# Four PSUM copies moved from VectorE to ScalarE, and six instead of four value and exponent buffers in attention

## The diff under test

The copies out of PSUM in the transposes of the normalise stage and in the three projections are done by ScalarE (`copy`) instead of VectorE (`tensor_copy`). In attention the rings for the value tiles and the exponents have six places instead of four.

```diff
@@ normalise: copy of each transposed tile into xnT
-                        tev = emit("v", lambda e, pa=pa, dst=dst: e.tensor_copy(
-                            out=dst, in_=pa), (ttr,))
+                        tev = emit("s", lambda e, pa=pa, dst=dst: e.copy(out=dst, in_=pa),
+                                   (ttr,))
@@ key, value and query projection: copy into kT, vst, qst (three places alike)
-                        tev = emit("v", lambda e, pa=pa, dst=dst: e.tensor_copy(
-                            out=dst, in_=pa), (tmm,))
+                        tev = emit("s", lambda e, pa=pa, dst=dst: e.copy(out=dst, in_=pa),
+                                   (tmm,))
@@ attention
-                vbuf = EB(nc.sbuf_tensor("vbuf", [128, 4 * 1024], BF16))
-                expT = EB(nc.sbuf_tensor("expT", [128, 4 * 256], BF16))
+                vbuf = EB(nc.sbuf_tensor("vbuf", [128, 6 * 1024], BF16))
+                expT = EB(nc.sbuf_tensor("expT", [128, 6 * 256], BF16))
-                vb_rd = [A_done] * 4
-                exp_rd = [A_done] * 4
+                vb_rd = [A_done] * 6
+                exp_rd = [A_done] * 6
-                            vsl = vb_ctr[0] % 4
+                            vsl = vb_ctr[0] % 6
-                            esl = tt % 4
+                            esl = tt % 6
```

More of the change, by code:

```diff
@@ L55, in build @@
              "xr0", "xr1", "gsv0", "gsv1", "gsq0", "gsq1",
-             "gv0", "gv1", "gv2", "gv3", "go",
+             "gv0", "gv1", "gv2", "gv3", "gv4", "gv5", "go",
              "sd0", "sd1", "hs0", "hs1", "qw", "sc2", "lo", "lb", "bi", "gb", "hb", "x2r")
```

## What the kernel has to compute

```python
x = x + _layernorm(attn(_layernorm(x)))      # x: (8, 4096, 1024) f32
x = x + _layernorm(ffn(_layernorm(x)))
# attn
q = x @ Wq; k = x @ Wk; v = x @ Wv           # 1024 x 1024 each, one head
scores = einsum('bsd,btd->bst', q, k)        # causal
out = einsum('bst,btv->bsv', softmax(scores / 32), v) @ Wo
# ffn: 3 residual blocks of two 1024 x 1024 4-bit linears with LoRA of rank 32,
# LayerNorm and GELU between the two
```

## Baseline

| | |
|---|---|
| time, runs of the kernel before | 5103.69 and 5212.70 us |
| the profiled execution | 5091.29 us, span 5089.5 us |
| spans of the eight cores | 5064.8 to 5089.5 us |
| busy over the span: TensorE, VectorE, ScalarE | 54%, 26%, 26% |
| 0 to 372 us, normalise and transpose | TensorE 66.89 us busy, VectorE 118.30, ScalarE 90.70 |
| 393 to 507 us, key projection | TensorE 113.05, VectorE 44.24, ScalarE 0.00 |
| 529 to 648 us, value projection | TensorE 112.96, VectorE 42.80, ScalarE 0.00 |
| 675 to 866 us, query projection | TensorE 124.55, VectorE 44.30, ScalarE 0.00 |
| 890 to 2010 us, in attention | TensorE 671.05, VectorE 256.48, ScalarE 260.88, granted clock 0.76 |

### One profiled run, no edit

How to read it: one execution, slowest core, us unless ns; L and a number is a source line. 1 busy time by engine, 2 the same in 40 slices (tenths; PEclk the granted TensorE clock), 3 DMA queues, 4 the chain that set the end, 5 groups by cost and what they waited for, 6 DMA issues and landing times.

```text
span 5089.5 us, 39346 instructions; the slowest of 8 cores (5064.8 to 5089.5 us)
## 1 busy us (share of the span) xinstructions
PE 2725.9 (54%) x12112; PEld 1135.5 (22%) x12112; DVE 1348.3 (26%) x2784; ACT 1339.0 (26%) x2401; POOL 217.7 (4%) x404
## 2 busy tenths in 40 slices
PE   1118855445657666752221565557565665556464
PEld 0003321222323333321100222222121222222121
DVE  3333322322121121122220322223222322223322
ACT  2220000222222222222220433333333433433333
POOL 0000111000101111100000000000000000000000
PEclk9999989667777877875555777777676777768677
DMA  1110222222323323322211001010101001010100
GB/s 51 46 54 18 88 72 83 81 77 78 100 84 95 95 87 100 96 80 75 74 48 22 21 9 46 13 54 13 46 21 46 21 5 49 13 54 13 46 21 29
DMA packets 129702, 270.18 MB, mean 53 GB/s; under 512 B 29718, under 2 KB 70934, under 8 KB 129500
## 3 DMA queue, kind: packets, MB, share of 16 engines
q1 hardware_dynamic: 74460, 137.62, 9.4%
q0 software_dynamic: 32000, 104.88, 6.3%
q10 hardware_dynamic: 23040, 25.18, 1.4%
HBM read 208.89 MB, written 58.72 MB: 53 GB/s over the span
## 4 chain that ended last, share of the span: by engine, by line
PE 41%; DVE 17%; ACT 17%; issue 14%; DMA 9%; DVEq 1%; SPq 1%; ACTq 0%; POOLq 0%; POOL 0%
PE PB L848 7%; PE PB L430 5%; PE PB L391 5%; DVE stp L119 4%; PE PB L778 3%; ACT L134 3%; ACT sqd L121 3%; DVE zbuf L798 2%; ACT gT L825 2%; PE PB L231 2%; PE PB L820 2%; PE PB L642 2%; ACT wT L648 2%; PE PB L493 2%; PE PB L832 2%
## 5 line engine op out<-in xcount | busy, mean ns | idle before, releaser
L778 PE MATMUL PB<-wT,hTb 128*128 128x512 bf16 x1536 | 448.0, 444 | 146.4 <-DVE zbuf L804 126.4
L848 PE MATMUL PB<-gT,wT 128*128 128x512 bf16 x1536 | 382.8, 394 | 22.1 <-ACT raT L837 22.1
L820 PE MATMUL PB<-ident,g_sb 128*128 128x128 bf16 x768 | 118.1, 293 | 467.9 <-ACT g_sb L811 329.3
L121 ACT ACTIVATE sqd<-PB 128x1024 bf16<-128x1024 f32 x160 | 162.4, 1015 | 718.5 <-DVE stp L119 550.4
L865 DVE TENSOR_TENSOR hTf<-PB,hTf 128x512 f32<-128x512 f32 x192 | 132.7, 691 | 794.3 <-PE PB L860 794.3
L391 PE MATMUL PB<-qbuf,kT 128*128 128x256 bf16 x2176 | 306.7, 290 | 31.1 <-DMA qbuf<-qTs 31.1
L119 DVE TENSOR_REDUCE stp<-PB 128x1 f32<-128x1024 f32 x160 | 195.2, 1220 | 370.0 <-PE PB L791 257.7
L430 PE MATMUL PB<-vbuf,expT 128*128 128x512 bf16 x1088 | 285.3, 385 | 0.0
L391 PEld LDWEIGHTS PB<-qbuf,kT 128*128 128x128 bf16 x2176 | 224.8, 104 | 119.0 <-issue 31.8
L778 PEld LDWEIGHTS PB<-wT,hTb 128*128 128x128 bf16 x1536 | 151.5, 108 | 427.6 <-issue 325.7
L642 PE MATMUL PB<-ident,dqb 128*128 128x128 bf16 x384 | 101.7, 265 | 268.4 <-ACT wT L648 168.5
(11 more groups left out here) (100 smaller groups left out, 3541.9 us busy)
## 6 DMA issues: line engine op xcount, KB each, us to landing
vbuf<-vs POOLq DMA_DIRECT2D x272, 256.0 KB, 3.1
qwt<-qw SPq DMA_DIRECT2D x48, 512.0 KB, 3.5
xtile<-x SPq DMA_DIRECT2D x32, 512.0 KB, 3.5
x_res<-x SPq DMA_DIRECT2D x32, 512.0 KB, 5.4
x2s<-x_sb ACTq DMA_DIRECT2D x32, 512.0 KB, 5.5
x2res<-x2s SPq DMA_DIRECT2D x32, 512.0 KB, 3.8
out<-x2res POOLq DMA_DIRECT2D x32, 512.0 KB, 2.9
gmb<-gm SPq DMA_DIRECT2D x24, 512.0 KB, 4.6
```

The lines of the kernel that those rows point to most:

```text
L121: t2 = emit("s", lambda e: e.activation(out=sqd[:, 0:W], in_=src_ap, func=AF.Square, accum_out=sq_ap), deps + war + (t1,))
L778: pY=pY: e.matmul(pY[:, oc * 512:(oc + 1) * 512], hTb[:, j * 512 + ssi * 128: j * 512 + (ssi + 1) * 128], wT[:, l1 * NJ * 1024 + j * 1024 ...
L820: ttr = emit("t", lambda e, j=j, ssi=ssi: e.transpose(pTc[:, ssi * 128:(ssi + 1) * 128], g_sb[:, ssi * 1024 + j * 128: ssi * 1024 + (j + 1 ...
L848: tmm = emit("t", lambda e, j=j, oo=oo, l2=l2, zsl=zsl: e.matmul(pZ[:, zsl * 512:(zsl + 1) * 512], wT[:, l2 * NJ * 1024 + j * 1024 + oo * 128:
```

## Timing with the edit

Run time went down by 0.93%.

The changed kernel takes 0.9907 of the time before (95% interval 0.9878 to 0.9935). Against the profiled 5091.29 us that is 47 us less (33 to 62). Its profiled execution took 5050.32 us, with a span of 5048.8 us on the slowest core. The plain medians, 5098.71 us over 24 runs after and 5103.69 us over 23 before, lie closer together because both hold runs in which the cores of a die ran at a lower clock; the ratio leaves those out.

A forecast was written before the change was run, and what follows sets the result against it. The prediction saw no engine full, each touched stage being a serial chain across engines. Its terms, -36 + 5 - 5 - 3 = -39 us, gave 5052 us, raised to 5058 for a lower clock, range 5025 to 5110.

The forecast's parts named there:

- the value projection: Value projection stage: said to be bound by its matmuls, like the key projection, so moving its copies gains nothing.
- the 6 us held back for the clock: After the projections: a lower granted clock may give some time back, so 5058 us was forecast instead of the summed 5052.
- the early weight casts: End of the normalise stage: first weight casts no longer queue behind the last copies, hiding one 5.1 us round of loads.
- The size per tile: Normalise stage: row sum runs during the copies, square follows the last copy; about 1.15 us less for 31 tiles, 36 us.
- The price of the copies: Normalise stage: slower ScalarE copies, 0.50 + 0.27 us a turn against 0.52 + 0.23 on VectorE, cost 5 us.
- the query copies: Query projection: 128x512 copy on the path waiting for the store, 0.6 us on ScalarE against 0.69, 3 us saved.
- The larger rings: Attention: six value buffers bring nothing, as the matmuls reading them show 0.0 us of idle time before them.
- The way to a slower time: Attention's 16 blocks: deeper value prefetch delays query loads, clock falls a little, adding 70 us; slower by over 2%: 2%.

## Looking back

### Why the prediction was right

The kernel became 0.9907 (0.9878 to 0.9935) of the time before, 47 us less; the forecast was 5058 us, 33 less than the profiled 5091.29, from a sum of 39. The direction, the place and the mechanism were right. Most terms came out too small, one step (the value projection) was wrong, and the 6 us held back for the clock were not needed; 0.9907 of the profiled time is 5044 us, 14 below the forecast.

**The main cause is VectorE's order in the normalise stage.** VectorE works through its instructions in order. The row sum of the next tile, 1.21 us, stood behind the last copy of this one, and the square on ScalarE and all that follows waited for it; the first weight casts stood behind the last copies in the same way. With only the copies of that stage moved to ScalarE the key projection starts at 348.0 us instead of 392.1, as with the whole change (347.9). With all copies left on VectorE and only the row sum issued earlier a tile takes 10.27 us instead of 11.38 and the key projection starts at 357.1 us, so 35 of the 44 us are the place of the row sum alone. Most of the rest, 7.3 us, is the early weight casts. The prediction had the row sum run during the copies; it runs still earlier, beside the ScalarE pass, and is over before the first transpose.

**The size per tile.** The prediction took 1.15 us off each tile and 0.16 back for slower copies, 31 us in all. A tile went from 11.38 to 10.16 us (in the changed kernel the square starts at 194.58 and 204.74), so 1.22 x 31 = 38 us. From the start of the last copy to the square it was 1.44 us and is 0.17, which is 1.27 less; from the end of the ScalarE pass to the first transpose it is 0.10 less; and seven turns of the copies are 0.17 longer. Two things were missed. The square does not follow the copy's end by 0.05 us: it starts 0.10 us before that end (204.57 + 0.27 = 204.84 against 204.74), now that both are on one engine. And the first transpose has one semaphore less to wait for, since the copy that frees its place in PSUM is now on the same engine as the pass that fills its input; with a second wait, for a VectorE result that was long there, put ahead of it the key projection starts at 351.2 us instead of 347.9. The price of the copies was close: 266 ns against 224, and 0.77 against 0.74 us a turn.

**The early weight casts.** The prediction gave 5 us for the round of loads that no longer queues behind the copies. With the casts made to wait for the last copy the start went from 347.9 to 355.2 us, 7.3 us. The prediction priced one load, 5.1 us. What counts is how much earlier the loads and casts start: they still take 18.0 us from the first cast to the first key matmul (18.4 before), and the first cast now stands 7.5 us ahead of the end of the last copy, beside the last tile's ScalarE pass, transposes and copies.

**The projections.** Nothing was forecast for key and value, because the matmuls were said to bind them. That is right for key (135.9 and 136.1 us). For value the step failed: the stage became 2.4 us shorter, 146.2 to 143.8. Its path goes through the copy and the store, since the matmuls of a tile wait for a store out of one of two buffers: in the chain two tiles took 7.37 us before and 7.24 after, with the copy at 0.70 and 0.59 us, and 16 pairs of tiles make about 2 us. With the copies of the normalise stage alone on ScalarE the stage took 145.5 us, and its matmuls waited 5.1 to 6.4 us for stores, by core; with the whole change it was 2.6 to 3.8 us. For the query copies 3 us were forecast, from 0.09 us less a copy; the copy went from 691 to 586 ns, 0.105 less, and the stage from 212.1 to 209.1 us. That agreement is in part luck: the stage spreads, 210.2 to 214.6 us in three other kernels with VectorE copies against 207.5 and 210.1 in two others with ScalarE copies.

**The larger rings.** Nothing was forecast. Alone they gave 0.9975 (0.9926 to 1.0024), with attention at 1379.1 us against 1379.8: no matmul of the kernel before had waited for a value tile.

**What would be given back.** The forecast held 6 us for a lower clock later on. There was none: attention and feed-forward took 1379.3 and 2287.3 us, against 1379.8 and 2287.3, and on core 0 the granted clock was 0.76 in attention and 0.74 in the feed-forward part, before and after. Over the whole span it reads 0.755 after and 0.757 to 0.758 before (medians of the dies); taking some 50 us at 1.00, the clock of the normalise stage, out of the mean makes this difference (an estimate: (5082 x 0.7575 - 50 x 1.00) / 5032 = 0.755). The way to a slower time, with query loads delayed by a deeper prefetch and a lower clock, did not come about: on core 0 the scores waited 31.1 us for the first query load before and 30.6 after.

### What to carry to other kernels

An engine that is busy for a third of a stage (VectorE, 118.30 of the first 372 us) can still set its time, by what stands ahead of what in its order. Where a group of engines take turns in a loop, look at what the next iteration's first operation is queued behind, and whether its input was there long before; here it was the row sum, and issuing it early gave 35 of the 44 us with every copy left where it was. Any other way of taking it from between the last copy and the square should do the same; that was not tried. Which engine makes a copy mattered less. For 128x512 f32 out of PSUM ScalarE took 586 ns against VectorE's 691, for 128x128 bf16 266 against 224. ScalarE took the same 586 ns for 512 columns of bf16, and VectorE's 292 ns for 256 columns of bf16 leads to an estimate of 0.43 us for 512, so look at the type in PSUM before the size. And a stage that looks full of matmuls can have its path through a store: where two buffers are stored in turn, add up matmuls, copy and store against the matmuls of two tiles.

### What the runs showed of the hardware

A semaphore wait that had long been met, for a second engine, cost 0.1 us ahead of a transpose: it was 0.25 us from the end of the ScalarE pass to the transpose with it, 0.15 without; over the 32 tiles the start of the key projection moved from 347.9 to 351.2 us. The kernel with VectorE copies and the early row sum has both waits, and has 0.25 us as well (199.82 to 200.07), as has the kernel before (208.82 to 209.07).

The rows of two neighbouring instructions of one engine can overlap: ScalarE's square starts 0.10 us before the row of the copy ahead of it ends, and VectorE's row sum, before, 0.09 us before (203.39 against 203.48). An operation that follows on the same engine without a wait was here quicker than one that follows on another, where a transpose's end to the copy's start takes 0.1 us and a copy's end to the next transpose 0.14.
